# Expert layer of a decoder: down products of a batch taken one batch later instead of two, with the transposes ahead of them and the row tiles turned sooner

**Profile.** The page is one execution under the profiler, slowest core; times in us unless marked ns, Lnnn a source line. Parts: engine busy times, 40 slices in busy tenths (PEclk is TensorE's granted clock), DMA queues, the critical chain, the costliest instruction groups (busy, mean ns, idle before and its releaser), DMA issues.

```text
span 495.4 us, 11493 instructions
## 1 busy us (share of the span) xinstructions
PE 466.8 (94%) x3407; PEld 400.4 (81%) x3407; DVE 386.9 (78%) x997; ACT 290.4 (59%) x750; POOL 205.7 (42%) x247
## 2 busy tenths in 40 slices
PE   6999999999999999999999999897999788999973
PEld 6789899899899999999899899877997454565542
DVE  5679987987987987987987988868888697456752
ACT  1667666666665765765765757465543455665540
POOL 4328722422422521521521412633711774567783
PEclk9999999999999999999999999999998999999998
DMA  7441310210310310210200095229996344665654
GB/s 195 132 126 34 100 41 10 84 46 3 86 49 0 86 52 0 84 53 0 81 25 0 10 357 187 86 91 303 306 298 202 101 139 135 220 175 171 185 181 147
DMA packets 60662, 56.72 MB, mean 114 GB/s; under 512 B 4896, under 2 KB 57968, under 8 KB 60528
## 3 DMA queue, kind: packets, MB, share of 16 engines
q1 hardware_dynamic: 55984, 45.18, 30.9%
q0 software_dynamic: 3936, 10.55, 7.6%
q10 hardware_dynamic: 704, 0.52, 0.3%
HBM read 45.72 MB, written 16.81 MB: 126 GB/s over the span
## 4 chain that ended last, share of the span: by engine, by line
PE 74%; DVE 9%; POOL 5%; issue 4%; ACT 2%; DMA 2%; DVEq 1%; POOLq 1%; SPq 0%; ACTq 0%
PE bank L995 19%; PE bank L996 18%; PE bank L997 18%; PE bank L1076 6%; PE bank L1397 5%; PE bank L1420 2%; POOL yg L896 2%; PE bank L1001 2%; POOL h_row L747 1%; DVE gate_of_odd L2103 1%; POOLq L892 1%; PE bank L1409 1%; DMA yg<-y_dram,y_slot 1%; POOL xs_dram L816 1%; DVE qk_lo L1784 1%
## 5 line engine op out<-in xcount | busy, mean ns | idle before, releaser
L707 POOL TENSOR_TENSOR w_lo<-st_c,w_hi 128x512 fp32r<-128x512 f32 x32 | 41.3, 1291 | 175.2 <-ACT w_hi L1481 175.2
L1518 ACT ACTIVATE prob<-bank,nmax 128x256 f32<-128x256 f32 x128 | 59.5, 470 | 74.2 <-DVE nmax L1792 73.7
L1792 DVE TENSOR_REDUCE nmax<-bank 128x2 f32<-128x512 f32 x64 | 44.1, 688 | 23.9 <-PE bank L997 23.9
L1807 DVE TENSOR_SCALAR prob<-prob,rinv 128x256 f32<-128x256 f32 x128 | 57.4, 490 | 2.3
L1784 DVE SCALAR_TENSOR_TENSOR qk_lo<-bank,b_col,qk_hi 128x512 fp32r<-128x512 f32 x64 | 47.7, 745 | 14.5 <-ACT qk_hi L1510 14.4
L1510 ACT ACTIVATE qk_hi<-bank,b_col 128x512 fp32r<-128x512 f32 x64 | 44.0, 688 | 22.2 <-PE bank L997 20.9
L995 PE MATMUL bank<-hT_hi,w_lo 128*128 128x512 f32 x128 | 51.3, 401 | 1.4 <-DVE qk_lo L1784 1.2
L1397 PE MATMUL bank<-moe_w,xT 128*64 x192 | 47.8, 387 | 4.6 <-DVE gate_of_odd L2103 3.8
L996 PE MATMUL bank<-hT_lo,w_hi 128*128 128x512 f32 x128 | 50.7, 396 | 0.0
L997 PE MATMUL bank<-hT_hi,w_hi 128*128 128x512 f32 x128 | 50.4, 394 | 0.0
L1399 PE MATMUL bank<-gate_of_odd,xT 128*64 128x256 f32 x192 | 47.9, 387 | 0.0
(11 more groups left out here) (285 smaller groups left out, 1501.9 us busy)
## 6 DMA issues: line engine op xcount, KB each, us to landing
y_dram<-ysb SPq DMA_DIRECT2D x24, 256.0 KB
moe_w<-in_w_gate SPq DMA_DIRECT2D x8, 512.0 KB, 8.4
moe_w<-in_w_up SPq DMA_DIRECT2D x8, 512.0 KB, 7.6
moe_w<-in_w_down SPq DMA_DIRECT2D x4, 1024.0 KB, 8.8
st_c<-in_wq_codes SPq DMA_DIRECT2D x16, 128.0 KB
st_c<-in_wk_codes SPq DMA_DIRECT2D x16, 128.0 KB
st_c<-in_wv_codes SPq DMA_DIRECT2D x8, 256.0 KB
st_c<-in_wo_codes SPq DMA_DIRECT2D x8, 256.0 KB
```

What stands on the lines that cost most here:

```text
L1518: ex = act.activation(prob[:, i % 4, qt, :], bS[i % 2][:, qt * S:(qt + 1) * S], ACT.Exp, bias=nmax[:, i % 2, qt:qt + 1], scale=-1.0, accum ...
L1792: dve.tensor_reduce(nmax[:, i % 2, :], bS[i % 2][:, :].rearrange("p (q k) -> p q k", q=2), AX.X, ALU.min).then_inc(v_max, 1)
L1807: sc = dve.tensor_scalar(prob[:, j % 4, qt, :], prob[:, j % 4, qt, :], rinv[:, j % 2, qt:qt + 1], None, ALU.mult)
```

**Starting point.**

| | us |
|---|---|
| median of three runs | 497.39 |
| the profiled execution, its own time | 497.15 |
| its span in the trace | 495.4 |
| TensorE busy in the span | 466.8 (94%) |
| VectorE busy | 386.9 (78%) |
| ScalarE busy | 290.4 (59%) |
| GpSimd busy | 205.7 (42%) |
| gate and up products, L1397: TensorE idle before them, of it for the copies of L2103 | 4.6, 3.8 |
| down products, L1420: TensorE idle before them, for `hidT` of L1650 | 2.6 |
| start of the loop's first product to the start of the last down product | 389.8 to 480.0 |

**Reference program.**

```python
x = x + attention(layernorm(x))            # weights in 4-bit codes and scales
x = x + routed_by_token(layernorm(x))      # 4 kinds of tokens
# what follows is the stage that the change touches
xs = layernorm(x).reshape(1024, 256)
scores = sigmoid(xs @ router_w.T)          # 32 experts
_, idx = top_k(scores + bias, 4)           # w: the 4 scores, scaled to sum 1
combine = zeros(1024, 32).at[token, idx].add(w)
for e in range(32):
    out += (silu(xs @ w_gate[e]) * (xs @ w_up[e])) @ w_down[e] * combine[:, e]
out += (silu(xs @ sw_gate) * (xs @ sw_up)) @ sw_down
x = x + out
```

**Change tried.** The down products of batch b-1 are issued in iteration b, behind `hidden_turns(b-1)` and the row pairs of the iteration; the loop has one iteration less. The row pairs 2 to 15 are turned in iterations 0 to 10 instead of 0 to 13, two of them in iterations 5, 7 and 9. ScalarE copies the transposed activations before it applies SiLU to the next batch, and the down weights of batch b before the result of batch b-1. VectorE does its routing side work behind the product of batches 0 to 6 instead of ahead of it. The gathers of `x_all` get a semaphore for each half, and GpSimd converts the slots of a half when that half is in. The down weights of the odd halves of batch 22 go to the first of the three places of `gate_of_odd`.

```diff
 ROWS = T * TOPK // SLOTS
 PAIRS_OF_ROWS = ROWS // 2
 LAST_AT = (7, 14)
+TURN_PAIRS = {0: (2,), 1: (3,), 2: (4,), 3: (5,), 4: (6,), 5: (7, 8), 6: (9,), 7: (10, 11), 8: (12,), 9: (13, 14), 10: (15,)}
 HOT = NT // 2
-assert NB * PACK == HALVES == 96 and STEPS == 2 * PACK
+assert NB * PACK == HALVES == 96 and STEPS == 2 * PACK and (2 * NB - 3) % 3 == 0
 CH = TOPK * NT
 EW = 3 * D
 
...
         t_rank, v_rank, v_sorted = sem("t_rank"), sem("v_rank"), sem("v_sorted")
         d_xs = [sem(f"d_xs{half}") for half in range(NH)]
         d_xa = [sem(f"d_xa{t}") for t in range(NT)]
-        d_x2, d_xt = sem("d_x2"), sem("d_xt")
+        d_x2, d_xt = sem("d_x2"), [sem(f"d_xt{half}") for half in range(2)]
         a_copy, t_turn, t_tab = sem("a_copy"), sem("t_turn"), sem("t_tab")
         p_rows = sem("p_rows")
         p_many = sem("p_many")
...
             for t in range(NT):
                 pool.wait_ge(t_gu, SH + 7 + t // 2)
                 pool.indirect_dma_start(out=x_all[:, t, :], out_offset=None, in_=x2_dram,
-                                        in_offset=bass.IndirectOffsetOnAxis(ap=dest[:, t:t + 1], axis=0)).then_inc(d_xt, 16)
+                                        in_offset=bass.IndirectOffsetOnAxis(ap=dest[:, t:t + 1], axis=0)).then_inc(d_xt[t // HT], 16)
 
             pool.wait_ge(v_slot, S_NEED)
             apart(pool)
             needed = [pool.value_load(need[0][0:1, q:q + 1], min_val=1, max_val=UNITS) for q in range(4)]
-            pool.wait_ge(d_xt, 16 * NT)
-            own(pool.tensor_scalar(y_slot[:, :, :], ordered, -1.0, None, ALU.mult))
             for n, (t, k) in enumerate(gather_order):
+                if k == 0 and n % HT == 0:
+                    pool.wait_ge(d_xt[n // HT], 16 * HT)
+                    own(pool.tensor_scalar(y_slot[:, n:n + HT, :], ordered[:, n:n + HT, :], -1.0, None, ALU.mult))
                 if k == 2 and n % NT == 0:
                     pool.wait_ge(t_x, ROWS)
                     pool.wait_ge(v_slot, S_NEED_2)
...
                     columns = hidT[:, b % 2 * 2 + i, :]
                     pe.matmul(o[0:HS, :], columns[:, 0:HS], weights_of(even_expert(b, i), 2 * D, D), start=True, stop=True,
                               skip_group_check=True)
-                    mm = pe.matmul(o[HS:SLOTS, :], columns[:, HS:SLOTS], down_of_odd[:, i, :], start=True, stop=True,
+                    odd = gate_of_odd[:, 0, i * D:(i + 1) * D] if b == NB - 2 else down_of_odd[:, i, :]
+                    mm = pe.matmul(o[HS:SLOTS, :], columns[:, HS:SLOTS], odd, start=True, stop=True,
                                    skip_group_check=True)
                 mm.then_inc(t_dn, 1)
 
...
             shared_down(SH - 1)
             turn_rows(1)
             pe.wait_ge(d_m, 16 * 20)
-            for b in range(NB + 2):
+            for b in range(NB + 1):
                 if b % 2 == 0 and b // 2 + 1 < NB // PACK:
                     load_experts(b // 2 + 1)
                 if b < NB:
                     gate_up_unit(b, 0)
                     gate_up_unit(b, 1)
+                if b in LAST_AT or b - 1 in LAST_AT:
+                    pe.wait_ge(a_row, 2 + sum(len(TURN_PAIRS.get(c, ())) for c in range(b)))
                 if b in LAST_AT:
                     pe.wait_ge(v_slot, (S_SORTED, S_TURNED)[LAST_AT.index(b)])
                     pe.transpose(bX[b % 2][0:TOPK * NT, 0:P], y_kt[:, :, :].rearrange("p k t -> p (k t)"),
...
                     pe.transpose(bX[b % 2][0:1, 0:TOPK * NT], last_of[:, :], ident[0:TOPK * NT, 0:TOPK * NT]).then_inc(t_tab, 1)
                 if b == 0:
                     pe.wait_ge(a_sh, SH)
-                if b >= 2:
-                    down_units(b - 2)
-                if 1 <= b <= NB:
+                if b >= 1:
                     hidden_turns(b - 1)
-                if b + 2 < PAIRS_OF_ROWS:
-                    if b == LAST_AT[0]:
+                for p in TURN_PAIRS.get(b, ()):
+                    if b == LAST_AT[0] and p % 2 == b % 2:
                         pe.wait_ge(v_slot, S_LAST)
-                    if b == LAST_AT[0] + 1:
+                    if b == LAST_AT[0] + 1 and p % 2 == b % 2:
                         pe.wait_ge(v_slot, S_MOST)
-                    turn_rows(b + 2)
+                    turn_rows(p)
+                if b >= 1:
+                    down_units(b - 1)
             pe.wait_ge(v_diag, len(diag_order))
             for t, k in tensor_order:
                 n = diag_order.index((t, k))
...
                 into = bank[ON_TENSOR.index(t)][:, 0:D]
                 pe.matmul(into, diags[n // PER][:, n % PER, :], home(k)[:, t, :], start=k == 0, stop=False, skip_group_check=True)
                 if k == TOPK - 1:
-                    pe.wait_ge(d_xt, 16 * NT)
+                    pe.wait_ge(d_xt[t // HT], 16 * HT)
                     pe.matmul(into, ident[:, :], x_acc[:, t, :], start=False, stop=True, skip_group_check=True).then_inc(t_cmb, 1)
 
 
...
 
                 for i in range(2):
                     e = act.snap(odd_at[b // PACK % 2 * STEPS + i * PACK + b % PACK], min_val=0, max_val=(NE - 1) * EW)
-                    wait(act, t_dn, SH + b)
+                    if b == NB - 2:
+                        wait(act, t_gu, SH + b + 1)
+                        into = gate_of_odd[:, 0, i * D:(i + 1) * D]
+                    else:
+                        wait(act, t_dn, SH + min(b, NB - 2))
+                        into = down_of_odd[:, i, :]
                     apart(act)
-                    act.copy(down_of_odd[:, i, :], moe_w[:, :, :].rearrange("p e m -> p (e m)")[:, bass.ds(e + 2 * D, D)]).then_inc(a_wd, 1)
+                    act.copy(into, moe_w[:, :, :].rearrange("p e m -> p (e m)")[:, bass.ds(e + 2 * D, D)]).then_inc(a_wd, 1)
 
             def shared_silu(n):
                 wait(act, t_gu, n + 1)
...
             load_odd(0)
             act.wait_ge(d_m, 16 * 20)
             silu(0)
-            row_copy(2)
-            for b in range(1, NB + 2):
-                if b % PACK == PACK - 1 and b // PACK + 1 < NB // PACK:
+            row_copy(TURN_PAIRS[0][0])
+            down_weights(0)
+            for b in range(1, NB + 1):
+                if b % PACK == PACK - 2 and b // PACK + 1 < NB // PACK:
                     load_odd(b // PACK + 1)
+                hidden_copy(b - 1)
                 if b < NB:
                     silu(b)
-                if b >= 2:
-                    finished_copy(b - 2)
-                if b <= NB:
-                    down_weights(b - 1)
-                    hidden_copy(b - 1)
-                if b + 2 < PAIRS_OF_ROWS:
-                    row_copy(b + 2)
+                for p in TURN_PAIRS.get(b, ()):
+                    row_copy(p)
+                if b < NB:
+                    down_weights(b)
+                finished_copy(b - 1)
             for t in ON_TENSOR:
                 act.wait_ge(t_cmb, ON_TENSOR.index(t) + 1)
                 act.copy(x_acc[:, t, :], bank[ON_TENSOR.index(t)][:, 0:D]).then_inc(a_cmb, 1)
...
                 dve.tensor_scalar(some, some, 1, None, ALU.add).then_inc(v_slot, 1)
 
             def slots_in_order():
-                dve.wait_ge(d_xt, 16 * NT)
+                for half in range(2):
+                    dve.wait_ge(d_xt[half], 16 * HT)
                 dve.tensor_scalar(y_kt[:, :, :].rearrange("p k t -> p t k"), ordered, -1.0, None, ALU.mult).then_inc(v_slot, 1)
 
             def add_shared(t):
...
                         dve.wait_ge(t_dn, SH)
                     gate_weights(b + 1, 0)
                 if b == NB - len(diag_order) // 2:
-                    dve.wait_ge(d_xt, 16 * NT)
-                for work_beside in beside.get(b, ()):
-                    work_beside()
+                    for half in range(2):
+                        dve.wait_ge(d_xt[half], 16 * HT)
+                if b not in range(7):
+                    for work_beside in beside.get(b, ()):
+                        work_beside()
                 product(b)
                 if b + 1 < NB:
                     gate_weights(b + 1, 1)
+                if b in range(7):
+                    for work_beside in beside.get(b, ()):
+                        work_beside()
                 for work_behind in behind.get(b, ()):
                     work_behind()
```

**Effect.** Change in run time: +0.36%.

The changed kernel took 498.5 us (median of 42 runs) beside 496.7 us for the kernel before (42 runs on the same chips). The ratio is 1.0036, with a 95% interval of 1.0026 to 1.0046: a small but real loss of about 1.8 us, where 1.8 us of gain was forecast.

What follows compares the result with a forecast made beforehand. TensorE was taken to pace the later batches, GpSimd's 32 result gathers to bound the end. Gathers ending near 486.5 instead of 488.3 us and VectorE's combining near 490 instead of 491 meant 1 to 3 us less: 495.6 us, range 492.0 to 499.0.

Steps and rivals of the forecast that it cites:

- The early batches: Before batch 11, VectorE's product ahead of its side work returns some of TensorE's 3.8 us, about what added pairs and waits cost.
- The exposed copy: Per batch on TensorE, turn 0.44, copy 0.37, hand-over about 0.2: 1.0 us instead of 0.36, 8 us over twelve batches.
- the shorter drain: At the end of TensorE's loop, two waits of 1.29 us before the change; shortening them returns about 1.5 us.
- The gathers: On GpSimd, last pairs turned two iterations earlier and the first half going alone start the first result gather 6 to 8 us earlier.
- The end of the stream: GpSimd's result gathers end near 486.5 us instead of 488.3, the last 16 of them at 1.25 us each.
- the third and fourth choice: GpSimd's result gathers for these choices wait for stores; a given store lands only 1.5 to 3 us later.
- without a pause: Before the change GpSimd issues the 32 result gathers continuously, one per 1.25 us, from 445.08 to 488.3 us.
- What ends the kernel: VectorE's combining, 20 operations of 0.41 us behind its last product, ends near 490 us, where it ended at 491.
- The price of the exposed wait: On TensorE, 0.65 us more a batch; the last product comes 6 to 7 us later, but results finish one batch sooner.

**Why the prediction was wrong.**

The main cause of the loss of 1.8 us: the change put VectorE's side work of batches 0 to 6 (table work for the routing) between its product of a batch and the register loads that the next batch's column copies need. Those loads then ran with nothing in front of them to hide them, VectorE's copies for the next batch came later, and TensorE lost 3.7 us up to batch 11 (46.84 us from batch 0 instead of 43.12). With the loads alone moved ahead of the side work this way took 44.08 us and the kernel 0.9976 of the time before (0.9955 to 0.9997); with VectorE's old order put back 43.05 us and 0.9982 (0.9961 to 1.0004); as changed 1.0036 (1.0026 to 1.0046). The loss needs the moved down products beside it: the new order alone, in the kernel before, gave 1.0009. Without the loss the gain would have been nearer to the forecast 1.8 us: those two ratios stand for 1.2 and 0.9 us, though the interval of the second includes no gain at all.

Point by point:

- **The early batches.** The forecast was that VectorE's product ahead of its side work gives back some of the 3.8 us that TensorE waits for weights, about what three more row pairs and short waits add before batch 11. This is the step that failed. It counted VectorE's operations, which are the same in both orders, and not what stands between them. What was added is there: an iteration with one row pair and without waits took 3.54 us before and takes 3.73 to 3.78 us now, one with two row pairs 3.98 us, together some 2.8 us over iterations 1 to 10 (an estimate from these rows). What was to be given back is not: TensorE waits 4.0 us for the gate copies instead of 3.8. With VectorE's old order and all else as changed the wait was 0.2 us, so the old order gave it back nearly whole, and the new one prevented that.
- **The exposed copy.** A period of 3.76 us (3.11 and 0.65) was forecast, and 3.73 us was measured. The sum of it was too large: 8 us over twelve batches was worked out against 3.11 us each, but batches 11 to 13 held row pairs before, and 11 to 14 took 3.5 us each, so it was 5.7 us; and the shorter drain gave back 2.3 us, not 1.5. That the last down products came 7.0 us later, as forecast (6 to 7), is thus luck: the wait and the drain brought 3.5 us instead of 6.5, and 3.7 us came from the early batches, where nothing was expected.
- **The gathers.** The first was forecast 6 to 8 us earlier. GpSimd was ready 6.1 us earlier, but the gather came only 0.4 us earlier: it idled 6.47 us for the store of batch 10. For this first gather the forecast had looked at what came ahead of it on its own engine and at its indices, and not at its data. The early loss also held that store back: with VectorE's old order the first gather came at 441.61 instead of 444.70 us. With the old row pairs it came at 444.83 us, and the time did not change measurably (1.0042). The end of the stream, 486.5 us, was right by luck: no gather behind the first waited for a store, as the third and fourth choice were to; they stood mostly 1.25 us apart, as before, and a gather that took 3.26 us in the trace before, which the forecast's "without a pause" had overlooked, did not come back.
- **What ends the kernel.** The forecast gave VectorE's combining 8.2 us behind its last product; it took 8.04 us and ended at 492.8, later than the forecast 490 by the early loss (with VectorE's old order it ended at 489.7). It left out TensorE's combining: 30 recorded products, 6.7 us behind the last down product, which before the change mostly ran while the gathers landed. They ended at 494.1 us and end the changed kernel.
- **The price of the exposed wait.** Taking it away (down products two batches behind again, all else as changed) ended TensorE's loop 7.1 us sooner and gave 0.9 us at the median (1.0018; its interval, 0.9989 to 1.0047, allows up to 2.3 us), since the stores and so the gathers come later in exchange. So the move was about even in itself: with row pairs and VectorE's order left as before it gave 0.9981 (0.9956 to 1.0005). The split of the wait for `x_all` was in both kernels and was not measured by itself.

Two things are open. VectorE's idle times ahead of the column copies of batches 2, 5 and 6 explain some 2 of the 3.8 us between the two orders of the changed kernel (3.75 us together with the new order, 1.5 with the old one); how the rest arises was not isolated. And the new order alone, in the kernel before, cost nothing that can be measured (1.0009, interval 0.9987 to 1.0031), though these idle times rose there too, from 2.0 to 3.5 us together; batch 11 came 0.6 us later, counted from batch 0. Why the same order costs 3.8 us beside the moved down products was not tried.

**What to carry to other kernels.**

Before work is moved on an in-order engine, write down what comes behind it that the profile doesn't count as work: register loads and waits on the engine's own results. Put such loads behind an operation that the engine doesn't wait for itself, not behind a chain in which each step waits for the last. And when a transfer is to start sooner, follow its indices and its data back to their sources: the later one decides.

**What the runs showed of the hardware.**

- Register loads on VectorE cost idle time that a row shows only as "issue", or ascribes to an unrelated releaser. Ahead of the column copy of batch 6 (one load of offsets and two of expert columns) it was 1.42 us behind a reduction that the program waits for, 0.76 us behind a product and a copy that it doesn't wait for there, and 0.15 us once the loads had been moved away. Ahead of that of batch 5 (one load of offsets alone) it was 0.93 and 0.67 us behind such a reduction (changed kernel, and the new order alone), and 0.01 us behind a product and a copy (changed kernel with the old order). Some places don't fit: behind a product and a copy that last kernel idled 1.42 us ahead of the column copy of batch 10, and the kernel before 1.27 us ahead of that of batch 6; why wasn't looked into. The Trainium skill, "Perfetto Trace Analysis", section "Sequencer Loop", says that the sequencer puts engine instructions into a queue and carries out control instructions itself. By that rule it can run its loads while queued copies still execute, and but for those places the traces agree: 0.76 us beside 1.42 us.
- The turn of activations (transposes of 128x128) started 0.33 us after the last 128x64 product, where products in one tiling start 0.22 us apart (456.76 to 457.09, with 458.56 to 458.78 beside it). Whether the change of tiling or something else takes the 0.1 us was not isolated.
- From the last compute operation to the end of the span it was 4.4 us before the change (490.98 to 495.4) and 2.2 us after it (494.51 to 496.7). Hence the compute ended 3.5 us later and the kernel only 1.3 us in these two traces. It was 2.2 to 2.3 us in all six traces in which TensorE's combining, copied out and stored by ScalarE, ended last, and 3.7 to 4.4 us in the three in which VectorE's last result came last or together with ScalarE's. Why the two differ wasn't looked into.
